# Convolution taps of five of eight channel blocks summed by accumulating DMAs, with GpSimd's drive steps moved

## The edit

For five of the eight channel blocks of each batch (`SCALED`: 0, 2, 3, 4 and 6), made while the batch before is scanned, ScalarE writes all four scaled copies of the projection: tap 0 into the block's `conv` slot, tap 1 into `yy`, tap 2 into `conv` slot 3, tap 3 into `xn`. GpSimd issues one accumulating DMA at step 10 that adds `yy` and `xn`, shifted by one column, into the two `conv` slots, and one at step 14 that adds slot 3, shifted by two, into the block's slot. The other three blocks keep the three passes on VectorE. GpSimd's drives become steps 1, 3, 7, 10, 13 in batches two and three (before: 1, 3, 6, 8, 11, 14, without 8 where fewer than two halves are made) and 1, 3, 6, 11, 14 in block 0 (before with 8); every step taken from it gets its drive from TensorE's spread and VectorE. For room `w_x` shares `conv` slot 3 and is loaded again for each batch, `conv` has three slots for blocks, `xn` lies next to `yy`, and the feed-forward layer's sums and squares of a row are taken in two halves into a spare half of `sums`. VectorE's gate arithmetic at step 10 comes after its scan in the blocks that use the DMAs.

```diff
-FRONT = [[(0, 0), (0, 1), (1, 0)], [(1, 1), (2, 0), (2, 1)], [(3, 0), (3, 1)], [(4, 0), (4, 1), (5, 0)],
-         [(5, 1), (6, 0), (6, 1)], [(7, 0), (7, 1)], [], []]
+FRONT = [[(0, 0), (0, 1), (1, 0)], [(2, 0), (2, 1), (1, 1)], [(3, 0), (3, 1)], [(4, 0), (4, 1), (5, 0)],
+         [(6, 0), (6, 1), (5, 1)], [(7, 0), (7, 1)], [], []]
+FINISH = [(), (0,), (1, 2), (3,), (4,), (5, 6, 7), (), ()]
+SCALED = (0, 2, 3, 4, 6)
...
-B_ROWS = (1, 3, 6, 8, 11, 14)
...
+KEPT = 5
+B_ROWS = [(1, 3, 6, 11, 14), (1, 3, 7, 10, 13), (1, 3, 7, 10, 13), (1, 3, 6, 11, 14)]
...
-ON_POOL = [(1, 14) if E == NE - 1 else (1, 6, 14) if E == NE - 2 else POOL_ROWS[E // NE] if ON_PE[E] else tuple(n for n in B_ROWS if n != 8 or len(HALVES[E]) > 1) for E in range(NBLK)]
+ON_POOL = [(1, 14) if E == NE - 1 else (1, 6, 14) if E == NE - 2 else POOL_ROWS[E // NE] if ON_PE[E] else B_ROWS[E // NE] for E in range(NBLK)]
...
-        w_x = sb("w_x", [P, NE, P])
...
-        conv = sb("conv", [P, 2, L])
+        conv = sb("conv", [P, 4, L])
+        w_x = conv[:, 3, :].rearrange("p (k c) -> p k c", c=P)
...
+        yy_xn = sb("yy_xn", [P, 2, L])
+        yy, xn = yy_xn[:, 0, :], yy_xn[:, 1, :]
...
+                if r == NE - 3 and m == 6 and b + 1 < B:
+                    sp.wait_ge(taps_summed, 16 * S_BEFORE[E])
+                    sp.dma_start(w_x[:, :, :], t_in["w_x"]).then_inc(w_x_in, 16)
...
+            def scaled_taps(E, i, backs):
+
+                U, h = HALVES[E][i]
+                c, x, scaled = U % NE, front_bank(E, i), (conv[:, U % 3, :], yy, conv[:, 3, :], xn)
+                for back in backs:
+                    to, tap = scaled[back][:, half(h)], ch[:, c, NC - 1 - back:NC - back]
+                    if back == 0:
+                        act.wait_ge(x_ready, HALF_INDEX[U, h] + 1)
+                        if h == 0 and U >= NE + 3:
+                            act.wait_ge(*stored(U - 3))
+                        nc.scalar.activation(to, x[:, :], ACT.Identity, bias=ch[:, c, NC:NC + 1], scale=tap)
+                    elif back == 2:
+                        if h == 0:
+                            act.wait_ge(u_used, NE)
+                            after(act, us_used, E // NE * 2 * NE)
+                            after(act, taps_summed, 16 * S_BEFORE[E])
+                        nc.scalar.activation(to, x[:, :], ACT.Copy, scale=tap)
+                    elif back == 3:
+                        if h == 0:
+                            after(act, xn_turned, 2 * (E - LATE + 1))
+                        nc.scalar.activation(to, x[:, :], ACT.Copy, scale=tap)
+                    else:
+                        if h == 0:
+                            after(act, yy_out, 16 * E)
+                        nc.scalar.activation(to, x[:, :], ACT.Copy, scale=tap).then_inc(x_taken, 1)
...
             def normalise(j):
                 act.wait_ge(nbias_ready, j + 1)
+                after(act, xn_turned, 2 * j)
+                if j <= FIRST_TAIL:
+                    act.wait_ge(pair_summed, 16 * S_BEFORE[j + LATE])
...
+                for i, at in enumerate(front_plan(E)[1]):
+                    if m == at and len(HALVES[E]) > i and HALVES[E][i] in S_HALF_INDEX:
+                        scaled_taps(E, i, (2, 3, 1))
...
+                dve.wait_ge(pair_summed, 16 * S_BEFORE[E + 1])
                 nc.vector.tensor_tensor(yy[:, :], gate[:, :], y_ps[:, :], ALU.mult).then_inc(yy_ready, 1)
...
                 for i, at in enumerate(front_plan(E)[2]):
-                    if m == at and len(HALVES[E]) > i:
+                    if m == at and len(HALVES[E]) > i and HALVES[E][i] in TAP_INDEX:
                         taps(E, i)
...
+            def add_scaled(E):
+
+                k = S_AT[E] % 3
+                pool.wait_ge(x_taken, S_HALF_INDEX[S_AT[E], 1] + 1)
+                nc.gpsimd.dma_start(conv[:, k::3 - k, 1:], yy_xn[:, :, 0:L - 1], accum_op=ALU.add).then_inc(pair_summed, 16)
+
+            def add_pair(E):
+
+                pool.wait_ge(pair_summed, 16 * S_BEFORE[E + 1])
+                nc.gpsimd.dma_start(conv[:, S_AT[E] % 3, 2:], conv[:, 3, 0:L - 2], accum_op=ALU.add).then_inc(taps_summed, 16)
...
+                if S_AT[E] is not None and m == 10:
+                    add_scaled(E)
+                if S_AT[E] is not None and m == 14:
+                    add_pair(E)
```

More of the change, by code:

```diff
@@ L89, in sizes_at @@
     return ((1, 2) if E < NE else (2, 3)) if ON_PE[E] else (0, 1)
-COMPLETE = [[U for U, h in (HALVES[E - 1][2:] if E else []) + HALVES[E][:2] if h == 1] for E in range(NBLK)]
-B_ROWS = (1, 3, 6, 8, 11, 14)
+COMPLETE = [[(E // NE + 1) * NE + c for c in FINISH[E % NE]] if E // NE + 1 < B else [] for E in range(NBLK)]
+TAP_INDEX, S_HALF_INDEX = ({u: i for i, u in enumerate(u for row in HALVES for u in row if (u[0] % NE in SCALED) == scaled)}
+                           for scaled in (False, True))
+S_AT = [next((row[1][0] for row in [HALVES[E]] if len(row) > 1 and row[1] in S_HALF_INDEX), None) for E in range(NBLK)]
+S_BEFORE = [sum(U is not None for U in S_AT[:E]) for E in range(NBLK + 1)]
+KEPT = 5
+B_ROWS = [(1, 3, 6, 11, 14), (1, 3, 7, 10, 13), (1, 3, 7, 10, 13), (1, 3, 6, 11, 14)]
 DIAGONALS = {0: (3, 5, 8, 10, 13), B - 1: (4, 8, 11, 13)}
@@ L184, in program @@
         sums = sb("sums", [P, DI])
-        xn = sb("xn", [P, DI])
         xnT = sb("xnT", [P, NE, P])
@@ L216, in program @@
         c_in = [sem(f"c_in{i}") for i in range(RING // 2)]
-        b_in = [sem(f"b_in{i}") for i in range(len(B_ROWS))]
-        u_out = [sem(f"u_out{i}") for i in range(2)]
+        b_in = [sem(f"b_in{i}") for i in range(KEPT)]
+        u_out = [sem(f"u_out{i}") for i in range(3)]
         res_out = [sem(f"res_out{h}") for h in range(2)]
@@ L222, in program @@
             "xrow_in", "bc_out", "u_again_in", "yy_out", "x_in"))
-        x0_ready, x_ready, conv_begun, conv_step, conv_done, u_ready, u_used, us_used, xd_copied = (sem(n) for n in (
-            "x0_ready", "x_ready", "conv_begun", "conv_step", "conv_done", "u_ready", "u_used", "us_used", "xd_copied"))
+        x0_ready, x_ready, conv_begun, conv_step, conv_done, u_ready, u_used, us_used, xd_copied, x_taken, pair_summed, taps_summed = (sem(n) for n in (
+            "x0_ready", "x_ready", "conv_begun", "conv_step", "conv_done", "u_ready", "u_used", "us_used", "xd_copied",
+            "x_taken", "pair_summed", "taps_summed"))
         first_begun, first_step, first_done = (sem(n) for n in ("first_begun", "first_step", "first_done"))
@@ L252, in program, with stored @@
         x1_out, sum_copied, sum_out = (sem(n) for n in ("x1_out", "sum_copied", "sum_out"))
+        rowsums_ready, nfirst_ready, sumsqs_ready, vfirst_ready = (
+            sem(n) for n in ("rowsums_ready", "nfirst_ready", "sumsqs_ready", "vfirst_ready"))
+        def stored(U):
+            return u_out[U % 3], 16 * (U // 3 + 1)
         def scan_of(step):
@@ L316, in store_u @@
                 sp.wait_ge(u_ready, U + 1)
-                if 2 <= U < NE:
-                    sp.wait_ge(u_out[U % 2], 16 * (U // 2))
-                sp.dma_start(u_rows[U], decay[:, U % DECAYS, :] if U < NE else conv[:, U % 2, :]).then_inc(u_out[U % 2], 16)
+                sp.dma_start(u_rows[U], decay[:, U % DECAYS, :] if U < NE else conv[:, U % 3, :]).then_inc(u_out[U % 3], 16)
             def load_us(b, s):
                 if s == 0:
-                    for i in range(2):
-                        sp.wait_ge(u_out[i], 16 * (b + 1) * (NE // 2))
+                    for U in range((b + 1) * NE - 3, (b + 1) * NE):
+                        sp.wait_ge(*stored(U))
                     sp.wait_ge(x_ready, HALF_INDEX[b * NE + NE - 1, 1] + 1)
@@ L354, in load_b @@
                 sp.wait_ge(bc_out, 16 * (b + 1))
-                if (b * NE, B_ROWS[i]) not in P_INDEX:
+                n = B_ROWS[b][i]
+                if (b * NE, n) not in P_INDEX:
                     return
-                last = max([0] + [P_INDEX[s] + 1 for s in P_STEPS if s[0] < b * NE and s[1] == B_ROWS[i]])
+                last = max([0] + [P_INDEX[s] + 1 for s in P_STEPS if s[0] < b * NE and s[1] == B_ROWS[s[0] // NE][i]])
                 after(sp, pool_drive, last)
-                sp.dma_start(b_rows[:, i, :], bc_d[b, B_ROWS[i]:B_ROWS[i] + 1, :].to_broadcast([P, L])).then_inc(b_in[i], 16)
+                sp.dma_start(b_rows[:, i, :], bc_d[b, n:n + 1, :].to_broadcast([P, L])).then_inc(b_in[i], 16)
             def store_yy(E):
@@ L419, in _ @@
             load_c(1)
-            for i in range(2, len(B_ROWS)):
+            for i in range(2, KEPT):
                 load_b(0, i)
@@ L430, in section @@
                         store_bc(b + 1)
-                    for i, n in enumerate(B_ROWS):
+                    for i, n in enumerate(B_ROWS[b]):
                         if m == max(n + 1, 6 + i):
@@ L484, in _ @@
                 sp.wait_ge(res_out[i], 16 * (NT - FIRST_TAIL))
-                sp.wait_ge(u_out[i], 16 * NBLK // 2)
+            for U in range(NBLK - 3, NBLK):
```

(59 more changed lines are left out.)

46 lines of the change are left out of this document (26 added, 20 removed).

## The computation

```python
x = einsum('ed,bld->bel', in_proj_w, ctx)
xc = causal depthwise conv of x, 4 taps            # per channel
u = silu(xc + conv_b)
x_dbl = einsum('ke,bel->bkl', x_proj_w, u)         # dt_lo (32), B (16), C (16)
delta = softplus(dt_proj_w @ dt_lo + dt_proj_b)
state = state * exp(delta * A) + (delta * u) * B   # per channel and state n, scanned over l
y = sum_n(state_n * C_n) + D * u
x1 = x + y * silu(layernorm(x))
out = x1 + W_base @ layernorm(x1) + b_base + top-2 rank-8 experts
```

## Where the time went without the edit

| | |
|---|---|
| median of 3 runs | 2007.42 us |
| profiled execution, its time | 2005.32 us |
| profiled execution, span | 2003.5 us |
| busy: TensorE, VectorE, ScalarE, GpSimd | 1794.9, 1720.6, 1336.0, 1642.7 us |
| share of the span | 90%, 86%, 67%, 82% |
| mean granted TensorE clock | 0.963 |
| DMA, mean over the span | 223 GB/s |

### Profiler output for the unedited kernel

One profiled execution on the slowest core, in us unless ns is written; L12 is line 12 of the kernel. 1 busy time (PEld: TensorE's weight loads), 2 busy tenths in 40 slices (PEclk: granted clock), 3 DMA queues, 4 the chain that ended last, 5 costly groups with the idle time before them and its releaser, 6 DMA issues.

```text
span 2003.5 us, 25091 instructions
## 1 busy us (share of the span) xinstructions
PE 1794.9 (90%) x9090; PEld 1172.4 (59%) x9090; DVE 1720.6 (86%) x1332; ACT 1336.0 (67%) x1926; POOL 1642.7 (82%) x508
## 2 busy tenths in 40 slices
PE   8778888887789899898899899899899999998999
PEld 3346666665555555555555555565677777765554
DVE  3699999999899999998899999998899999994111
ACT  3486667666577777766677777766877777773332
POOL 0298999987999999999999999999899999996100
PEclk9898999889789999999899999999999999999999
DMA  4655665686686677697776777697777777776100
GB/s 155 220 200 204 205 210 204 211 305 246 234 296 207 239 243 248 215 330 267 259 220 221 245 236 240 213 335 249 221 240 240 241 241 241 241 251 221 51 32 32
DMA packets 121691, 446.17 MB, mean 223 GB/s; under 512 B 10592, under 2 KB 43616, under 8 KB 88800
## 3 DMA queue, kind: packets, MB, share of 16 engines
q1 hardware_dynamic: 114800, 419.93, 59.8%
q0 software_dynamic: 6768, 24.64, 6.3%
HBM read 381.62 MB, written 62.91 MB: 222 GB/s over the span
## 4 chain that ended last, share of the span: by engine, by line
PE 39%; DVE 27%; issue 14%; POOL 12%; ACT 5%; DMA 3%; DVEq 0%; SPq 0%; POOLq 0%; ACTq 0%
DVE state L1323 16%; PE bank_a L665 10%; POOL prod L1461 9%; PE y_ps L606 9%; DVE row L1305 7%; PE row L600 3%; PE bank_b L665 3%; DVE conv L1297 3%; PE row L687 3%; PE row L563 2%; PE bank_b L520 2%; POOL drive_rows L1453 2%; DMA yy_d<-yy 2%; ACT decay L1018 2%; PE bank_a L676 1%
## 5 line engine op out<-in xcount | busy, mean ns | idle before, releaser
L1461 POOL TENSOR_TENSOR prod<-state,c_rows 128x2048 f32<-128x2048 f32 x256 | 1168.6, 4571 | 121.9 <-DVE state L1323 71.5
L1323 DVE TENSOR_TENSOR_SCAN state<-decay,row 128x1024 f32<-128x1024 f32 x365 | 830.3, 2283 | 23.0 <-POOL prod L1461 7.8
L606 PEld LDWEIGHTS y_ps<-ident,prod 128*128 128x128 f32 x4096 | 488.3, 146 | 293.8 <-issue 153.7
L606 PE MATMUL y_ps<-ident,prod 128*128 128x128 f32 x4096 | 559.1, 283 | 89.0 <-POOL prod L1461 88.7
L1018 ACT ACTIVATE decay<-delta,a 128x1024 f32<-128x1024 f32 x365 | 411.6, 1140 | 54.0 <-DVE state L1323 53.4
L1305 DVE TENSOR_TENSOR row<-du,row 128x1024 f32<-128x1024 f32 x301 | 364.3, 1210 | 28.2 <-PE row L563 28.0
L665 PE MATMUL bank_a<-w_o,xnT 128*128 128x512 f32 x816 | 380.8, 596 | 7.0 <-ACT sums L1085 7.0
L1453 POOL TENSOR_TENSOR drive_rows<-du,b_rows 128x1024 f32<-128x1024 f32 x147 | 355.3, 2417 | 6.9 <-DMA b_rows<-bc_d 6.9
L1323 DVE TENSOR_TENSOR_SCAN state<-row,drive_rows 128x1024 f32<-128x1024 f32 x147 | 334.1, 2272 | 11.4 <-POOL prod L1461 7.9
L1018 ACT ACTIVATE row<-delta,a 128x1024 f32<-128x1024 f32 x147 | 164.2, 1117 | 205.4 <-DVE state L1323 205.3
L563 PE MATMUL row<-parts,sel 96*128 96x512 bf16 x602 | 188.0, 394 | 70.1 <-DVE state L1323 63.8
(11 more groups left out here) (162 smaller groups left out, 1913.5 us busy)
## 6 DMA issues: line engine op xcount, KB each, us to landing
c_rows<-bc_d SPq DMA_DIRECT2D x256, 1024.0 KB, 5.8
xrow<-in_x SPq DMA_DIRECT2D x32, 512.0 KB, 8.2
skip<-u_d SPq DMA_DIRECT2D x32, 512.0 KB, 8.1
yy_d<-yy SPq DMA_DIRECT2D x32, 512.0 KB, 9.8
u_d<-conv SPq DMA_DIRECT2D x24, 512.0 KB, 7.5
ctx<-u_d SPq DMA_DIRECT2D x48, 256.0 KB, 6.8
x<-in_x SPq DMA_DIRECT2D x24, 512.0 KB, 10.6
x<-yy_d POOLq DMA_DIRECT2D x24, 512.0 KB, 9.6
```

What stands on the lines that cost most here:

```text
L606: last = nc.tensor.matmul(y_ps[:, i * P:(i + 1) * P], source[:, i * P:(i + 1) * P], ident[:, :], start=(first and i % (H // P) == 0), stop ...
L1323: nc.vector.tensor_tensor_scan(state[:, q % STATES, :], factor, term, 0.0, ALU.mult, ALU.add).then_inc(scan_done, 1)
L1461: nc.gpsimd.tensor_tensor(prod[:, i:i + 2, :], state[:, i:i + 2, :], c_rows[:, i:i + 2, :], ALU.mult).then_inc(prod_ready, 1)
```

## Timing with the edit

Change in run time: +0.77%.

The changed kernel took 2022.7 us (median of 5 runs, 2017.01 to 2029.6) beside 2006.75 us of the kernel before: a ratio of 1.0077, with a 95% interval of 1.0061 to 1.0092. It is 16 us slower; 12 us faster were forecast. The profiled execution has a span of 2025.8 us.

What follows compares the result with a forecast made beforehand. VectorE and GpSimd were taken to share the limit, VectorE leading in the first batch. 12 us off there, 8 off batches two and three, less 8 of delays, made 12 us off: 1995 us, range 1973 to 2030.

Steps and rivals of the forecast that it cites:

- That VectorE leads in the first batch, so that 12 us come off there: First batch: VectorE falls to about 384 us, GpSimd at about 402 then bounds and waits less for scans; 12 us off.
- That GpSimd stays level in batches two and three, and 4 us come off each: Batches two and three: VectorE about 417 us, GpSimd unchanged at 431; only some waiting for scans goes, 4 us off each.
- The issues were taken at 3.2 us per block: GpSimd's list: ten accumulating issues per batch, 1155 ns for 128 rows and 2 us for 256, 16 us added.
- The taps were taken too dear: VectorE, each batch: thirty taps of 749 ns leave it, 22.5 us.
- That ScalarE's extra work is free, because it is not at its limit: ScalarE, each batch: some 15 to 20 us of added work, with the engine not at its limit.
- That moved drives find room on VectorE: Batches two and three: six drives move, 14.7 us off GpSimd and 7.3 us onto VectorE, which ends at about 417.
- Slower C rows and a wait for the first landing, 8 us in all: Three batches: slower C rows and GpSimd waiting for the first accumulation before issuing the second cost some 8 us.
- the way to the other side that was named: GpSimd: 1 MB accumulation taking 17 us or more stalls 15 blocks 3 us each, 2032 us; slower by over 0.3%: 0.27.

## Review

### Why the prediction was wrong

**The main cause.** Relief of VectorE was bought with work for ScalarE and GpSimd, whose ordered lists also set its pace, and it did not pay for that. Over the first three batches VectorE has 43.9 us less work and stands idle 60.9 us more. The measured steps from the kernel before to the changed one (rows three to five leave taps 1 to 3 of the five channel blocks out of the sums, in row five beyond the first columns):

| kernel | us |
|---|---|
| before | 2006.9 |
| all but the path of the taps (moved drives, slots, split sums) | 2039.6 |
| and the taps of five channel blocks off VectorE, ScalarE's three further copies of one column only | 1993.9 |
| and ScalarE's three further copies in full | 2007.1 |
| and the two accumulating DMAs, of 64 columns | 2018.0 |
| and the DMAs in full: the change | 2022.7 |

The taps off VectorE give 45.7 us in this order of steps, but the moved drives and their company had cost 32.7 and the copies cost 13.2. So the changed kernel without its DMAs takes 2007.1 us, as before, and the DMAs add 15.6 us: that is the loss. In this sense the DMAs are its cause; that there was no gain to set against them is the other half. The steps don't simply add. With GpSimd's drives as before, the taps off VectorE and the copies on ScalarE, but no DMA, the kernel took 2015.5 us, 9 us slower than before; with the DMAs 2034.5 us. The moved drives cost 30.6 us alone and gained 12 us within the change.

**That VectorE leads in the first batch, so that 12 us come off there.** This step failed most. That batch became 6.9 us longer in the profiled execution. Two things were wrong in it. The relief itself was worth little there: without the DMAs VectorE has 18.9 us less work in that batch (403.7 to 384.8), and the batch is 0.8 us shorter. And the place of the issues in GpSimd's list was left out of account. The step was read from averages: 406 us busy of 435 on VectorE, 388 on GpSimd, and 33.7 us in which GpSimd waited for scans. Those waits lie in the middle of a block: in block 3 the last one, of 3.2 us, ends at 277.2 us. From there GpSimd of the kernel before ran without idle time to 315.8 us, into block 4, whose first scan is at 303.9 us. The issues at steps 10 and 14 were put into that stretch. In the changed kernel GpSimd's timeline from there reads:

```profile
288.34 1.21 POOL L1583 DMA_DIRECT2D conv<-yy_xn  x1
289.12 2.83 POOL L1549 TENSOR_TENSOR drive_rows<-du,b_rows 128x1024 f32<-128x1024 f32 x1
...
302.72 1.34 POOL L1588 DMA_DIRECT2D conv<-conv  x1
303.33 3.15 POOL L1549 TENSOR_TENSOR drive_rows<-du,b_rows 128x1024 f32<-128x1024 f32 x1
305.66 5.29 POOL L1557 TENSOR_TENSOR prod<-state,c_rows 128x2048 f32<-128x2048 f32 x1
314.10 4.52 POOL L1557 TENSOR_TENSOR prod<-state,c_rows 128x2048 f32<-128x2048 f32 x1 [3.14 <-DMA c_rows<-bc_d]
```

The product of steps 14 and 15 ends at 310.95 us, 2.0 us later than before (308.99). TensorE can add step 14's half of it only then (311.01 us), next in its list come 2.5 us of products by the diagonal, and only then step 15's half (315.14 us). `y_ps` is complete that late. TensorE's and VectorE's timelines show:

```profile
311.01 1.97 PE L631 MATMUL y_ps<-ident,prod 128*128 128x128 f32 x8 [1.77 <-POOL prod L1557]
...
309.00 1.21 DVE L1390 TENSOR_TENSOR row<-du,row 128x1024 f32<-128x1024 f32 x1
311.09 2.29 DVE L1408 TENSOR_TENSOR_SCAN state<-decay,row 128x1024 f32<-128x1024 f32 x1 [0.88 <-POOL prod L1557]
316.21 1.22 DVE L1416 TENSOR_TENSOR yy_xn<-gate,y_ps 128x1024 f32<-128x1024 f32 x1 [2.84 <-PE y_ps L631]
317.35 2.28 DVE L1408 TENSOR_TENSOR_SCAN state<-decay,row 128x1024 f32<-128x1024 f32 x1
```

From the scan of step 2 of block 4 to that of step 3 it takes 6.3 us; before it took 4.4 us, and without the DMAs 3.6. At steps 6 and 9 of block 3, where taps had been, the gaps to the next scan shrank from 5.5 and 4.4 us to 3.4 and 2.2. Part of that gain is lost at step 7 (2.2 to 3.9 us) and step 13 (4.4 to 5.8 us), but not by the DMAs: without them these gaps are 4.0 and 5.8 us too. At step 7 the scan waits 1.6 us for TensorE, at step 13 the taps that VectorE has kept wait 1.2 us for ScalarE. What the DMAs add stands in the first steps of a block, behind the issues of the block before: at steps 0, 1 and 2 block 3 takes 2.9, 4.6 and 6.3 us with them and 2.2, 3.4 and 4.6 without, which makes the 3.5 us between its 55.7 and 52.2 us. With both DMAs cut to 64 columns GpSimd had no wait of 3.14 us for C rows there, and block 3 still took 55.7 us. So in this block it is the issues that cost, not the bytes.

**That GpSimd stays level in batches two and three, and 4 us come off each.** The first half held: GpSimd is busy 427.3 and 432.2 us in these batches, 430.0 and 434.8 before. The issues were taken at 3.2 us per block, 16 us per batch. The next instruction starts 1.4 us later for the two of them, and the work behind them ends 2.1 us later (blocks 1 to 4); over three batches GpSimd is busy 31.4 us more with the DMAs than without (1215.9 to 1247.3), 10.5 us per batch. The Trainium skill, in Perfetto Trace Analysis, section DMA Instruction — SWDGE (GPSIMD), says that the end printed for such an issue is the end of the descriptor generation, not of the data's movement; the trace agrees: 1.2 us are printed where landing takes 11.6 us. The term was one and a half times too large, and these batches still became 6.2 and 3.9 us longer instead of shorter. The taps were taken too dear as well: printed at 749 ns, one takes 0.67 us from start to start, and VectorE's work fell by 43.9 us in three batches where the forecast had some 52.

**That ScalarE's extra work is free, because it is not at its limit.** Its size was about right: counted by batch it is 12.0, 22.9 and 22.5 us more, and 67% to 69% over the span. The conclusion failed. Without the DMAs the copies cost 13.2 us. ScalarE makes the decay of each GpSimd step only after an earlier scan has freed its place. The copies stand in front of such decays in the same list, as in block 18 of the changed kernel:

```profile
1128.48 0.67 ACT L949 ACTIVATE conv<-bank_b,ch 128x512 f32<-128x512 f32 x1
1129.05 0.68 ACT L953 ACTIVATE yy_xn<-bank_b,ch 128x512 f32<-128x512 f32 x1
1129.62 0.69 ACT L957 ACTIVATE yy_xn<-bank_b,ch 128x512 f32<-128x512 f32 x1
...
1137.31 1.28 ACT L871 ACT_TABLE_LOAD   x1
1138.61 1.12 ACT L1074 ACTIVATE row<-delta,a 128x1024 f32<-128x1024 f32 x1
...
1139.81 2.29 DVE L1408 TENSOR_TENSOR_SCAN state<-row,drive_rows 128x1024 f32<-128x1024 f32 x1 [1.76 <-ACT row L1074]
```

From the copies to that decay ScalarE has no idle time, so the copies put the decay off. Scans waited 18.0 us in 15 waits for such decays over the first three batches, where they had waited 1.8 us; in 11 of them, 14.5 us, copies stand before the decay with no idle time of ScalarE between. With the copies cut to one column it was 8.2 us. A further 6.5 us went to gate arithmetic that waited for the last copy.

**That moved drives find room on VectorE.** Alone they cost 30.6 us, where 13 drives of 1.21 us are 16 us. VectorE had no wait in blocks 10, 12 and 13 before, only 0.7 us of gaps too short to be counted as waits. With the drives moved alone it was busy 16.5 us more over three batches and idle 17.4 us more, in waits for TensorE's rows and for ScalarE; that one drive more shifts it against their lists is a reading of this and was not tested by itself. Giving away step 8 with every other step left in place cost 25.5 us. Within the change they did find room: 2034.5 us with the steps of before, 2022.7 us with the new ones.

**Slower C rows and a wait for the first landing, 8 us in all.** GpSimd waited 31.3 us for C rows from 95 to 1440 us, before 21.7 us, 17.0 us without the DMAs and 12.3 us with DMAs of 64 columns. So the bytes do make C rows late; on the whole time what they cost is the 4.7 us between full and short DMAs, which are not clear of noise. GpSimd never waited for the first accumulation before it issued the second: the 1 MB landed in 11.6 us (median), and 14.3 us or more passed between the two issues. So the way to the other side that was named, a landing of 17 us that stalls each of 15 blocks by 3 us, did not come about. The side was that one, by another mechanism.

The Trainium skill (Perfetto Trace Analysis, Identifying the Most-Contended Engine) advises to judge VectorE, ScalarE and GpSimd by their occupancy and to work on the highest first. VectorE was the highest of the three at 86%. These runs agree in part: beside the moved drives, the taps off VectorE gave 45.7 us with ScalarE's copies at one column. But in the whole change 43.9 us less of VectorE's work in three batches came with a slower kernel, so here the measurement decides: the highest occupancy did not tell whether the exchange paid.

What stays open: why the wait for TensorE's rows is 35 to 60 us in every variant whose taps left VectorE (20.2 us before). The traces lead back to ScalarE again. If TensorE's list is followed back from each late row to its last idle time, that idle time was a wait for ScalarE in front of 5.1 of the 20.2 us before, 22.8 of 38.1 us in the changed kernel, 28.4 of 35.6 without the DMAs and 40.2 of 58.5 with GpSimd's steps of before and no DMAs. Which part of ScalarE's new order makes TensorE wait was not tested: with the copies cut to one column it is still 28.5 of 43.5 us. Open too is how much the bytes of the DMAs cost, and the lower granted clock of TensorE. That clock alone does not explain the loss: without the DMAs it was 0.957, below the 0.963 of before, at the same time of 2007 us.

### What to carry to other kernels

Where several nearly full engines are tied to each other in ordered lists, look at which stretch of a block has no idle time on which engine before work is placed there: the average idle time of the engine says nothing on it, and two issues that put off GpSimd's work by 2.1 us in its full stretch cost a block 3.5 us. Price the helper's side as well as the side that is relieved: three further copies of each half on an engine that is 67% busy cost 13 us, since many of them stood before something that the scans needed. Undo each half of a double change by itself, since a half that costs 31 us alone may gain 12 us beside the other.

### What the runs showed of the hardware

- An accumulating DMA of 256 rows from SBUF to SBUF prints 1.21 us on GpSimd, and the next instruction starts 0.78 us after it; of 128 rows 1.34 us and 0.6 us. The instructions behind it print longer (2.83 us for a drive of 2.35 us), while from start to start they take what they took before. Their ends are late in earnest: TensorE, where it waited for a product, began 55 ns (median) after its printed end, for 30 products that print about 4.53 us and for 16 behind an issue that print about 4.98 us alike. In a stretch without idle time a pair of issues so puts off the end of the work behind it by 2.1 us, and its start by 1.4 us.
- 1023 KB landed in 11.6 us and 64 KB of as many rows in 5.4 us. The Trainium skill (DMA: Bandwidth & Descriptors, Anatomy of one DMA — SWDGE (gpsimd) path) gives 2.0 us and bytes/436e3; by that, as an estimate, it would be 4.4 and 2.2 us. The landings in this loaded kernel are over twice that; the measurement decides.
- The granted TensorE clock of the profiled executions was 0.963 before and 0.948 to 0.957 in every variant, the faster one included (0.956); the 128x512 matmul into `bank_a` went from 596 to 608 ns on average in the changed kernel. What this costs was not taken apart.
